# A three-layer graph network on one core: shorter layer starts, two pairs ahead, later waits for message stores

## The chip, the core and the metric

The kernel runs on one core of a Trainium2 chip. The metric is the device time of one execution in microseconds. Five engines work from queues of their own and wait for each other by semaphores: PE (matrix products), DVE and ACT (element-wise work), POOL (here almost only gathers) and SP (here only a queue that issues DMA transfers). Copies between HBM and the on-chip memory run on 16 DMA engines.

## What is computed

`x` has 100000 rows of 128 values; 25000 edges `src`, `dst` are sorted by `dst`. The output is `x` plus a three-layer network of relu(layernorm(`x`)):

```python
def _sage_conv(x, src, dst, Wl, bl, Wr):
    agg = _mean_agg(x, src, dst, x.shape[0])      # mean of x[src] over the edges into each dst
    return agg @ Wl.T + bl + x @ Wr.T
def _batch_norm(x, gamma, beta):
    mu = jnp.mean(x, axis=0)
    var = jnp.mean(jnp.square(x - mu), axis=0)
    return (x - mu) * jax.lax.rsqrt(var + EPS) * gamma + beta
...
h = jax.nn.relu(_batch_norm(_sage_conv(h, src, dst, Wl0, bl0, Wr0), gamma0, beta0))   # 128 -> 256
h = jax.nn.relu(_batch_norm(_sage_conv(h, src, dst, Wl1, bl1, Wr1), gamma1, beta1))   # 256 -> 256
h = _sage_conv(h, src, dst, Wl2, bl2, Wr2)                                            # 256 -> 128
return jax.nn.log_softmax(h, axis=-1)
```

The batch norm needs sums over all 100000 rows, so a layer can only be scaled when the one before is complete.

## The kernel before

Layer one, two and three are `l = 0, 1, 2`. A **block** is 256 nodes (391 blocks); a **pair** is 256 edges (98 pairs, about one for every four blocks). For a pair POOL gathers the source rows (`gather`, L623 to L635, two indirect DMAs into `edge_rows`), PE transposes them (`turn`, L732, into `ps_m`), ACT applies the scale of the layer before, `scale_c` and `shift_c`, with relu (`copy_hT`, L861), PE multiplies by `Wl`, ACT or DVE divides by the count and writes the message into `y_sb`, and SP stores it to `y` in HBM (`store_messages`, L523). For a block SP loads its rows, two blocks at a time (`load_rows`, L465), and a **window**, the 128 rows of `y` from its first edge on (`load_window`, L547). PE turns the rows and adds the window's rows, chosen by a 0/1 matrix `sel`, to the product with `Wr`. ACT copies the result out and squares it (`z_sq`), DVE adds the squares up (`sums`, L1164), and SP stores the block. Layer three has a log-softmax in their place and loads `x` again on POOL.

A window must not be loaded before the messages it may hold have landed in HBM. That is what `messages_stored` (L527, its wait's end shows at L528) is for: SP waits there for the landing of a pair's store.

The order is a table of step numbers. A stage `(offset, fn)` does block `i` at step `n = i - offset`, a pair stage pair `i` at step `n = 4i - offset`; at each step an engine goes through its stages in the order of the list, and it stands still at any wait. The steps up to 11 and the last ones are unrolled with constant `i`; the rest is a loop over 12 steps. The start of a layer is thus what pairs have to do at negative steps. For SP:

```python
AHEAD = 3
WINDOW = [6, 5, 13]
STORE = [AHEAD * EVERY + w + 2 for w in WINDOW]     # EVERY = 4
passes(sp, apart, [(0, STORE[l], store_messages), (None, AHEAD * EVERY + WINDOW[l], messages_stored)],
       lambda with_more: [two((10, 8, 10)[l], load_rows), ... WINDOW[l], load_window ..., two(0, store_blocks)], all_stored)
```

So a pair's store is issued at `4i - STORE` and awaited two steps later, and block `4i`'s window comes when pairs up to `i + 3` have landed. Gathers, transposes, products and messages of the pairs have offsets relative to `STORE`.

Each layer is one of two arms of a branch (`passes`, L415); with this data it is always the second, the common loop. Between two layers (L796 to L810 on PE, L1216 to L1242 on DVE) PE sums the moments over partitions into `ps_m[0]`, DVE and ACT turn them into scale and shift (`s_bn_ready`), and DVE clears the accumulators. POOL waits for all stores of the layer before (L617 to L620), PE and ACT wait for `s_bn_ready` (L715, L828), each ahead of the branch.

Of the kernel before, what the change touches and what calls it, by code (L numbers as in the profile page):

```python
# [8 lines left out]
ALU = mybir.AluOpType  # L9
# [8 lines left out]
def gnn_kernel(nc, x, src, dst, Wl0, bl0, Wr0, gamma0, beta0, Wl1, bl1, Wr1, gamma1, beta1, Wl2, bl2, Wr2, out):  # L18
# [12 lines left out]
    U = 6  # L31
# [4 lines left out]
    AHEAD = 3  # L36
# [21 lines left out]
    with ExitStack() as ctx:  # L58
# [264 lines left out]

        META_SORTED = 3
# [8 lines left out]
        WINDOW = [6, 5, 13]  # L333

        STORE = [AHEAD * EVERY + w + 2 for w in WINDOW]
# [229 lines left out]
        def _(pool):  # L565
# [49 lines left out]
            for l in range(3):  # L615
                e = edge[l]
                if l > 0:  # L617

                    for c in range(U // 2):
                        pool.wait_ge(node[l - 1].stored[c], node[l - 1].all_moved(c))  # L620
                source = x if l == 0 else z_dram[l - 1]

                def gather(i, u, t, v, w):  # L623


# [3 lines left out]
                    pool.tensor_copy(idx_ring[:, u, :], src_col[:, bass.ds(i * 2, 2)]).then_inc(e.idx, 1)  # L629
                    pool.wait_ge(e.idx, i + 1)  # L630
                    pool.sem_inc(s_gate_pool, 1)
                    for a in range(2):
                        pool.indirect_dma_start(out=edge_rows[:, u, a * K_IN[l]:(a + 1) * K_IN[l]], out_offset=None, in_=source,  # L633
                                                in_offset=bass.IndirectOffsetOnAxis(ap=idx_ring[:, u, a:a + 1], axis=0),
# [31 lines left out]
        def _(pe):  # L666
# [46 lines left out]
            for l in range(3):  # L713
                W = K_OUT[l]
                if l > 0:  # L715
                    pe.wait_ge(s_bn_ready, l)

                def stages(r, kind, with_more=False):
                    def turn(i, u, t, v, w):

                        q = filled(i) if kind == "n" else P
                        if l == 0:
                            pe.wait_ge(r.rows, i + 1)
                            pe.wait_ge(r.rows_act, i + 1)
# [69 lines left out]
                if l < 2:  # L794

                    pe.wait_ge(node[l].acc, BLOCKS)  # L796
                    pe.wait_ge(edge[l].summed, PAIRS)
                    pe.wait_ge(s_h_sum, l + 1)
                    for c in range(2):
                        for a in range(2):  # L800
                            pe.matmul(ps_m[0][:, c:c + 1], acc_y[:, a, c * P:(c + 1) * P], ones[:, 0:1],
                                      start=(a == 0), stop=False, skip_group_check=True)
                        for k in range(CH[l]):
                            pe.matmul(ps_m[0][:, c:c + 1], wT[:, 2 * l + 1, k, c * P:(c + 1) * P], h_sum[:, k:k + 1],
                                      start=False, stop=(k == CH[l] - 1), skip_group_check=True)
                    for c in range(2):
                        for j in range(2):
                            mm = pe.matmul(ps_m[0][:, 2 + c:3 + c], acc_sq[:, j * W + c * P:j * W + (c + 1) * P],
                                           ones[:, 0:1], start=(j == 0), stop=(j == 1), skip_group_check=True)
# [5 lines left out]
        def _(act):  # L815
# [10 lines left out]
            for l in range(3):  # L826
                W = K_OUT[l]
                if l > 0:  # L828
                    act.wait_ge(s_bn_ready, l)

                act.preload_act_table_set("sqrt_and_others" if l < 2 else "natural_log_exp_and_others")

                def stages(r, kind):
# [80 lines left out]
                if l < 2:  # L914
                    act.wait_ge(s_bn, 6 * (l + 1) + 6 * l)
# [5 lines left out]
        def _(dve):  # L921
# [135 lines left out]
            for l in range(3):  # L1057
                W = K_OUT[l]

                def stages(r, kind, with_more=False):  # L1060
# [92 lines left out]
                    def message_sums(i, u, t, v, w):  # L1153

                        dve.wait_ge(r.out, i + 1)
                        after(dve, r.summed, i, 1)
# [109 lines left out]
```

## Time and profile before

| what | value |
|---|---|
| median of 3 runs | 3171.28 us (3168.85 to 3175.16) |
| profiled execution, its own time | 3175.07 us |
| span of its instructions | 3173.4 us |
| busy in the span: PE, DVE, ACT, POOL | 2903.6, 2751.3, 2786.5, 1103.0 us |
| last group of moment matmuls begins, end of layers one and two | 1048.3 and 2187.3 us |
| DMA | 824.72 MB, mean 260 GB/s |

Times in the rows are counted from the span's start. "Busy" leaves out register, branch, semaphore and DMA-issuing instructions; SPq and POOLq are the queues' own instructions. In the chain of waits, "issue" is time in which an engine waited for nothing that the profile shows.

### The profile page before, as it was taken

The page shows a single profiled execution, that of the slowest core. Times are in us where ns is not written, and L with a number is a line of the kernel's source. Part 1 is how long each engine was busy: PE and PEld are TensorE (multiplying, and loading weights), DVE is VectorE, ACT ScalarE, POOL GpSimd, SP SyncE. Part 2 cuts the span into 40 slices and gives each one's busy share as a digit, 9 for nine tenths or more (in the row PEclk, how much of TensorE's full clock was granted, in tenths as well). Part 3 has the DMA queues.
Part 4 walks back from the last instruction along what each step waited for, and adds up shares of the span by engine and source line. Part 5 has one row for each costly group of instructions (what it writes and reads, how often), then busy time and mean ns, then how long its engine had stood idle before and what let it go on. Part 6 is the DMA issues. An engine that isn't in the chain of part 4 may idle for free.

```text
span 3173.4 us, 100430 instructions
## 1 busy us (share of the span) xinstructions
PE 2903.6 (91%) x21392; PEld 2712.9 (85%) x21393; DVE 2751.3 (87%) x9676; ACT 2786.5 (88%) x8719; POOL 1103.0 (35%) x1105
## 2 busy tenths in 40 slices
PE   1899999999999799999999999997998988998888
PEld 0677777777777699999999999996998888888888
DVE  3899999999999599999999999996777777777777
ACT  0899999999999599999999999995898988888888
POOL 2322222222220344444444444412343334333331
PEclk8899999999999899999999999998999999999999
DMA  1688888888888588888998899885999999999998
GB/s 40 203 256 257 256 255 260 256 259 255 258 262 255 182 278 279 278 280 278 282 279 280 281 280 281 279 270 160 287 294 277 281 277 280 280 284 278 284 277 258
DMA packets 613212, 824.72 MB, mean 260 GB/s; under 512 B 56870, under 2 KB 384804, under 8 KB 613092
## 3 DMA queue, kind: packets, MB, share of 16 engines
q1 hardware_dynamic: 572164, 707.54, 71.4%
q0 software_dynamic: 40928, 115.88, 13.2%
q8 instruction: 39, 0.64, 0.1%
q14 instruction: 81, 0.66, 0.1%
HBM read 502.24 MB, written 320.96 MB: 259 GB/s over the span
## 4 chain that ended last, share of the span: by engine, by line
PE 54%; DMA 19%; SPq 10%; issue 8%; ACT 4%; DVE 4%; POOL 1%; ACTq 0%; DVEq 0%; POOLq 0%
PE ps_z L770 17%; DMA y<-y_sb 12%; PE ps_t L732 8%; PE ps_z L778 8%; PE ps_z L751 7%; PE ps_z L747 6%; PE ps_m L770 4%; SPq L546 4%; SPq L465 3%; DMA win<-y 3%; DMA rows_in<-z 3%; SPq L547 2%; PE ps_m L732 2%; PE ps_m L778 2%; ACT y_sb L873 1%
## 5 line engine op out<-in xcount | busy, mean ns | idle before, releaser
L861 ACT ACTIVATE n_hT<-ps_t,shift_c,scale_c 128x256 f32<-128x256 f32 x1564 | 836.0, 567 | 161.9 <-PE ps_t L732 158.4
L778 PE MATMUL ps_z<-wT,n_hT 128*128 128x128 f32 (+1 forms) x4692 | 821.8, 312 | 0.2 <-ACT n_hT L861 0.2
L778 PEld LDWEIGHTS ps_z<-wT,n_hT 128*128 128x128 f32 x4692 | 683.4, 193 | 42.4 <-ACT n_hT L861 0.6
L633 POOL DMA_INDIRECT edge_rows<-z,idx_ring x392 | 572.6, 1461 | 241.0 <-POOL idx_ring L629 167.3
L751 PE MATMUL ps_z<-win,sel 128*128 128x256 f32 (+1 forms) x3128 | 648.1, 330 | 0.0
L629 POOL COPY idx_ring<-src_col 128x2 int32 (+1 forms) x294 | 176.0, 599 | 1186.9 <-DVE e_h_rows L1091 515.7
L732 PE MATMUL ps_t<-ident,rows_in 128*128 128x128 f32 x3128 | 476.9, 275 | 86.2 <-DMA rows_in<-z 85.4
L1164 DVE TENSOR_TENSOR acc_sq<-acc_sq,z_sq 128x512 f32<-128x512 f32 (+1 forms) x782 | 529.4, 677 | 6.5 <-ACT z_sq L884 6.1
L882 ACT ACTIVATE z_sb<-ps_z 128x512 f32<-128x512 f32 (+1 forms) x782 | 478.5, 612 | 43.6 <-PE ps_z L770 33.2
L751 PEld LDWEIGHTS ps_z<-win,sel 128*128 128x128 f32 x3128 | 473.7, 192 | 24.6
L884 ACT ACTIVATE z_sq<-ps_z 128x512 f32<-128x512 f32 (+1 forms) x782 | 481.5, 616 | 0.0
L732 PEld LDWEIGHTS ps_t<-ident,rows_in 128*128 128x128 f32 x3128 | 362.3, 141 | 105.2 <-DMA rows_in<-z 84.9
L770 PE MATMUL ps_z<-w_lo,n_hT_hi 128*128 128x256 f32 x1564 | 443.4, 284 | 0.0
L770 PE MATMUL ps_z<-w_hi,n_hT_hi 128*128 128x256 f32 x1564 | 442.6, 283 | 0.0
L770 PE MATMUL ps_z<-w_hi,n_hT_lo 128*128 128x256 f32 x1564 | 442.1, 283 | 0.0
L1172 DVE TENSOR_TENSOR w_raw<-ps_z,bias 128x256 f32<-128x256 f32 x391 | 165.9, 424 | 226.1 <-PE ps_z L778 212.5
L1136 DVE TENSOR_SCALAR sel<-node_of_col,block_base,win 128x256 f32<-128x256 f32 x782 | 318.6, 407 | 34.0 <-DMA win<-y 32.2
L465 POOL DMA_DIRECT2D w_raw<-in_x x195 | 144.6, 742 | 478.2 <-DVE z_sb L1195 462.8
L891 ACT ACTIVATE z_sq<-w_raw,neg_max 128x128 f32<-128x128 f32 (+1 forms) x782 | 304.8, 396 | 0.0
L770 PEld LDWEIGHTS ps_z<-w_lo,n_hT_hi 128*128 128x128 f32 x1564 | 298.6, 191 | 0.0
L770 PEld LDWEIGHTS ps_z<-w_hi,n_hT_lo 128*128 128x128 f32 x1564 | 298.2, 191 | 0.0
L770 PEld LDWEIGHTS ps_z<-w_hi,n_hT_hi 128*128 128x128 f32 x1564 | 297.9, 190 | 0.2
(174 smaller groups left out, 6296.1 us busy)
## 6 DMA issues: line engine op xcount, KB each, us to landing
z<-z_sb SPq DMA_DIRECT2D x390, 512.0 KB
rows_in<-z SPq DMA_DIRECT2D x390, 512.0 KB
win<-y SPq DMA_DIRECT2D x782, 128.5 KB
y<-y_sb SPq DMA_DIRECT2D x196, 257.0 KB, 4.4
rows_in<-in_x SPq DMA_DIRECT2D x195, 256.0 KB
w_raw<-in_x POOLq DMA_DIRECT2D x195, 256.0 KB
out_dram<-z_sb SPq DMA_DIRECT2D x195, 256.0 KB
win<-y SPq DMA_DIRECT2D x391, 64.5 KB
```

The lines of the kernel that those rows point to most:

```text
L465: eng.dma_start(*((there, here) if store else (here, there))).then_inc(s, 16)
L633: pool.indirect_dma_start(out=edge_rows[:, u, a * K_IN[l]:(a + 1) * K_IN[l]], out_offset=None, in_=source, in_offset=bass.IndirectOffsetOn ...
L732: mm = pe.transpose(ps[:, (2 * c + j) * P:(2 * c + j) * P + q], a, ident[0:q, 0:q])
L751: pe.matmul(ps[0:q, j * W:(j + 1) * W], sel[:, v, j, 0:q], win[:, u, 0:W], start=(j == 0), stop=False, skip_group_check=True)
L770: mm = pe.matmul(ps[0:q, j * W:(j + 1) * W], h[:, p, c, j, 0:q], wt[:, side, c, 0:W], start=(kind == "e" and j == 0 and c == 0 and h is hi ...
L778: mm = pe.matmul(ps[0:q, j * W:(j + 1) * W], r.hT_sb[:, v, c, j, 0:q], wT[:, 2 * l + (kind == "n"), c, 0:W], start=(kind == "e" and j == 0 ...
L861: ins = act.activation(r.hT_sb[:, v, c, :, 0:q], a, ACT.Relu, bias=shift_c[:, l - 1, c:c + 1], scale=scale_c[:, l - 1, c:c + 1], accum_out ...
L882: act.activation(z_sb[0:q, u, :], ps_z[v][0:q, :], ACT.Copy).then_inc(r.out, 1)
L884: act.activation(z_sq[0:q, v, :], ps_z[v][0:q, :], ACT.Square).then_inc(r.sq, 1)
L891: ins = act.activation(z_sq[0:q, v, j * COUT:(j + 1) * COUT], t_sb[0:q, u, j, :], ACT.Exp, bias=neg_max[0:q, u, j:j + 1], accum_out=exp_su ...
L1136: ins = dve.tensor_scalar((sel_r if SPLIT[l] else sel)[:, v, :, :], node_of_col[:, :, :], block_base[:, bass.ds(i, 1)], win[:, u, W:W + 1] ...
L1164: dve.tensor_tensor(acc_sq[0:q, :], acc_sq[0:q, :], z_sq[0:q, v, :], ALU.add).then_inc(r.acc, 1)
```

## The change

Five edits. (1) `AHEAD` is 2 and the last window offset 11: block `4i`'s window needs pairs up to `i + 2`. A store is awaited four steps after its issue (`w + 4`), so `STORE` goes from 20, 19, 27 to 18, 17, 23 and `messages_stored` from 18, 17, 25 to 14, 13, 19. (2) POOL's wait for the stores of the layer before moves from ahead of the branch to the first gather; PE's and ACT's wait for the scale to the first edge transpose (which waits only until DVE has read the moments) and the first `copy_hT`. (3) Where `i` is a constant, a gather reads its indices in `src_col` and not from a copy. (4) The moment matmuls stand in the order in which their inputs come, each group behind its own wait, and the sum over `h_sums` ahead of the last block's squares. (5) DVE's arithmetic for the scale takes ten steps to `shift_c` and not eleven with two memsets among them; the accumulators are cleared behind it, after layer one only.

```diff
-    AHEAD = 3
+    AHEAD = 2
...
-        WINDOW = [6, 5, 13]
-        STORE = [AHEAD * EVERY + w + 2 for w in WINDOW]
+        WINDOW = [6, 5, 11]
+        STORE = [AHEAD * EVERY + w + 4 for w in WINDOW]
...
-                if l > 0:
-                    for c in range(U // 2):
-                        pool.wait_ge(node[l - 1].stored[c], node[l - 1].all_moved(c))
...
                 def gather(i, u, t, v, w):
+                    if l > 0 and isinstance(i, int) and i == 0:
+                        for c in range(U // 2):
+                            pool.wait_ge(node[l - 1].stored[c], node[l - 1].all_moved(c))
...
+                    if isinstance(i, int):
+                        pool.sem_inc(e.idx, 1)
+                        index = [src_col[:, 2 * i + a:2 * i + a + 1] for a in range(2)]
+                    else:
+                        pool.tensor_copy(idx_ring[:, u, :], src_col[:, bass.ds(i * 2, 2)]).then_inc(e.idx, 1)
+                        pool.wait_ge(e.idx, i + 1)
+                        pool.sem_inc(s_gate_pool, 1)
+                        index = [idx_ring[:, u, a:a + 1] for a in range(2)]
...
-                if l > 0:
-                    pe.wait_ge(s_bn_ready, l)
...
+                        if kind == "e" and l > 0 and isinstance(i, int) and i == 0:
+                            pe.wait_ge(s_bn, BN_STEPS * (l - 1) + BN_MOMENTS)
                         ps = r.turns[v % len(r.turns)]
...
-                    pe.wait_ge(node[l].acc, BLOCKS)
                     pe.wait_ge(edge[l].summed, PAIRS)
-                    pe.wait_ge(s_h_sum, l + 1)
                     for c in range(2):
                         for a in range(2):
                             pe.matmul(ps_m[0][:, c:c + 1], acc_y[:, a, c * P:(c + 1) * P], ones[:, 0:1],
...
+                    pe.wait_ge(s_h_sum, l + 1)
+                    for c in range(2):
                         for k in range(CH[l]):
...
+                    pe.wait_ge(node[l].acc, BLOCKS)
                     for c in range(2):
                         for j in range(2):
...
-                if l > 0:
-                    act.wait_ge(s_bn_ready, l)
                 act.preload_act_table_set("sqrt_and_others" if l < 2 else "natural_log_exp_and_others")
...
+                        if kind == "e" and l > 0 and isinstance(i, int) and i == 0:
+                            act.wait_ge(s_bn_ready, l)
                         act.wait_ge(r.turned, i + 1)
...
+                        if isinstance(i, int) and i == BLOCKS - 1:
+                            dve.wait_ge(r.hT, BLOCKS)
+                            dve.tensor_reduce(h_sum[:, 0:CH[l]], h_sums[:, 0:CH[l], :], AX_X, ALU.add).then_inc(s_h_sum, 1)
                         dve.wait_ge(r.sq, i + 1)
...
-                    step(dve.tensor_scalar(T(1), ps_m[0][:, 2:4], 1.0 / N, None, ALU.mult))
                     step(dve.tensor_tensor(T(2), T(0), T(0), ALU.mult))
-                    step(dve.tensor_tensor(T(3), T(1), T(2), ALU.subtract))
+                    step(dve.scalar_tensor_tensor(out=T(3), in0=ps_m[0][:, 2:4], scalar=1.0 / N, in1=T(2), op0=ALU.mult, op1=ALU.subtract))
...
-                    step(dve.memset(acc_y[:, :, :], 0.0))
-                    step(dve.memset(acc_sq[:, :], 0.0))
                     dve.tensor_tensor(shift_c[:, l, :], T(9), bet, ALU.add).then_inc(s_bn_ready, 1)
+                    if l == 0:
+                        dve.memset(acc_y[:, :, :], 0.0).then_inc(s_bn, 1)
+                        dve.memset(acc_sq[:, :], 0.0).then_inc(s_bn, 1)
```

What this makes of the instruction order stands at three places. First, PE from the moment matmuls of layer two to the first transpose of layer three (`e_loaded0`: the first pair's rows; the row behind the branch reads the same in both arms). Before, then now:

```order
L801 MATMUL ps_m<-ones,acc_y 128x1 [waits s_h_sum,e1_summed,n1_acc]
L801 MATMUL ps_m<-ones,acc_y 128x1
L804 MATMUL ps_m<-h_sum,wT 128x1 x2
L801 MATMUL ps_m<-ones,acc_y 128x1 x2
L804 MATMUL ps_m<-h_sum,wT 128x1 x2
L808 MATMUL ps_m<-ones,acc_sq 128x1 x4
L415 COMPARE_AND_BRANCH [waits s_bn_ready]
L732 MATMUL ps_m<-ident,edge_rows 128x128 [waits e_loaded0]
```

```order
L806 MATMUL ps_m<-ones,acc_y 128x1 [waits e1_summed]
L806 MATMUL ps_m<-ones,acc_y 128x1 x3
L811 MATMUL ps_m<-h_sum,wT 128x1 [waits s_h_sum]
L811 MATMUL ps_m<-h_sum,wT 128x1 x3
L816 MATMUL ps_m<-ones,acc_sq 128x1 [waits n1_acc]
L816 MATMUL ps_m<-ones,acc_sq 128x1 x3
L419 COMPARE_AND_BRANCH
L739 MATMUL ps_m<-ident,edge_rows 128x128 [waits s_bn,e_loaded0]
```

The branch has lost its wait, and the wait for `n1_acc` has moved behind the first two groups. POOL's branch (`n_stored0` to `n_stored2`: the block stores) has lost its wait to the first gather in the same way, and the copies into `idx_ring` ahead of the gathers are gone there.

Second, SP at the start of layer three (`e2_out`: a message is ready; `e_stored0` to `e_stored2`: message stores landed, taken in turn). Before, then now:

```order
L523 DMA y<-y_sb 128x2x129 [waits e2_out]
L523 DMA y<-y_sb 128x2x129 [waits e_stored0,e2_out]
L523 DMA y<-y_sb 128x2x129 [waits e_stored1,e2_out]
L523 DMA y<-y_sb 128x2x129 [waits e_stored2,e2_out]
L546 TENSOR_LOAD start_line [waits e_stored0]
...
L547 DMA win<-y 128x129
...
L465 DMA rows_in<-z 128x2x512
```

```order
L527 DMA y<-y_sb 128x2x129 [waits e2_out] x2
L527 DMA y<-y_sb 128x2x129 [waits e_stored0,e2_out]
L527 DMA y<-y_sb 128x2x129 [waits e_stored1,e2_out]
L550 TENSOR_LOAD start_line [waits e_stored2]
...
L551 DMA win<-y 128x129
L469 DMA rows_in<-z 128x2x512
```

Four landings ahead of the first window have become three, the second store no longer waits for the first, and one window, not three windows and a fifth store, stands ahead of the first row load.

Third, SP in the loop of layer three, from one message store on (`n2_turned`, `n2_out`, `n2_prod`: a block's transpose, output, product is done). Before, then now:

```order
L523 ISA [waits e2_out]
L523 DMA y<-y_sb 128x2x129
...
L547 DMA win<-y 128x129
...
L465 ISA [waits n2_turned]
L465 DMA rows_in<-z 128x2x512
...
L465 ISA [waits n2_out]
L465 DMA out_dram<-z_sb 128x2x256
L527 ISA
L436 REGISTER_ALU [waits e_stored1]
```

```order
L527 ISA [waits e2_out]
L527 DMA y<-y_sb 128x2x129
L531 ISA
L440 REGISTER_ALU [waits e_stored2]
L550 ISA [waits n2_prod]
...
L551 DMA win<-y 128x129
```

Before, the wait came half a period behind the store and meant that store. Now it stands right behind a store and means the one before it.

## Rows read from the trace of the kernel before

**Rows 1.** Stretches: us, busy PE, PEld, DVE, ACT, POOL, PE clock, DMA share, GB/s.

```profile
110.00:1040.00 930.00, 883.52 (x4421) 731.48 (x4420) 875.25 (x4178) 901.83 (x2866) 220.51 (x261) 1.00 0.82 256
1100.00:2170.00 1070.00, 1070.00 (x9112) 1070.00 (x9111) 1069.70 (x2568) 981.75 (x2751) 450.85 (x263) 1.00 0.89 279
2247.00:3120.00 873.00, 786.17 (x6796) 765.75 (x6795) 654.98 (x2414) 767.06 (x2681) 335.20 (x439) 0.99 0.94 282
```

**Rows 2.** SP's waits at L528, layer two, then three: us, times, longest.

```profile
SPq L528 <- DMA y<-y_sb: 3.9, 12, 0.6
...
SPq L528 <- DMA y<-y_sb: 81.6, 76, 2.5
```

**Rows 3.** Line L523 in layer three: issue time in ns, first and last start.

```profile
L523 SPq DMA_DIRECT2D y<-y_sb x90: 390/390/485, 2247.1 to 3119.8; - x90
```

**Rows 4.** Chain of waits, 2400 to 2700 us by line; one landing in it.

```profile
by line: DMA y<-y_sb 48.0%; SPq L546 12.8%; issue 12.0%; SPq L465 9.4%; SPq L547 8.5%; DMA rows_in<-z 5.5%; SPq L523 1.0%; PE ps_z L778 0.9%; PE ps_t L732 0.8%; PE ps_z L751 0.4%; SPq L403 0.4%; SPq L436 0.4%; SPq L522 0.3%; SPq L528 0.2%; 
...
2599.87 5.99 DMA y<-y_sb
```

**Rows 5.** All engines' waits in layer three, 2240 to 3150 us.

```profile
PE ps_t L732 <- DMA rows_in<-z: 78.2, 84, 2.8
```

**Rows 6.** Chain of waits at the start of layer two: start us, us, what.

```profile
1046.39 2.50 issue
...
1054.31 3.37 issue
...
1072.23 3.73 DMA y<-y_sb
...
1076.04 0.39 SPq L465
...
1082.68 0.37 SPq L547
...
1084.29 6.01 DMA win<-y
...
1091.33 1.23 PE ps_z L747 x4
```

**Rows 7.** Chain of waits at the start of layer three.

```profile
2193.06 4.17 issue
...
2218.48 4.86 DMA rows_in<-z
```

**Rows 8.** POOL's timeline, start of layer two: start us, us, instruction, idle before.

```profile
1051.46 1.00 POOL L633 DMA_INDIRECT edge_rows<-z,idx_ring  x1 [0.30 <-issue]
1052.47 0.19 POOL L629 COPY idx_ring<-src_col 128x2 int32<-128x2 int32 x1
1053.54 1.02 POOL L633 DMA_INDIRECT edge_rows<-z,idx_ring  x1 [0.88 <-POOL idx_ring L629]
```

**Rows 9.** PE's timeline between layers one and two.

```profile
1046.14 0.58 PE L801 MATMUL ps_m<-ones,acc_y 128*128 128x1 f32 x4 [2.45 <-DVE h_sum L1227]
...
1048.26 1.84 PE L808 MATMUL ps_m<-ones,acc_sq 128*128 128x1 f32 x8
```

**Rows 10.** DVE's timeline between layers one and two.

```profile
1044.83 0.69 DVE L1164 TENSOR_TENSOR acc_sq<-acc_sq,z_sq 80x512 f32<-80x512 f32 x1 [1.03 <-ACT z_sq L884]
...
1052.67 0.48 DVE L1240 MEMSET acc_y<- 128x512 f32 x1 [0.17 <-DVE bn_tmp L1239]
...
1053.85 0.16 DVE L1242 TENSOR_TENSOR shift_c<-bn_tmp,cols_in 128x2 f32<-128x2 f32 x1
```

**Rows 11.** DVE's timeline, start of layer three: the fourth pair's message.

```profile
2209.16 0.61 DVE L1108 TENSOR_SCALAR y_sb<-ps_m,inv_col 128x128 f32<-128x128 f32 x2
```

**Rows 12.** Chain of waits at the start of layer one.

```profile
94.44 3.44 DMA edge_rows<-in_x,idx_ring
```

**Rows 13.** Stretches of 10 us in layer three, columns as in rows 1.

```profile
2240.00:2250.00 10.00, 9.36 (x85) 9.17 (x84) 7.96 (x30) 9.12 (x34) 5.14 (x7) 1.00 0.98 299
...
3140.00:3150.00 10.00, 10.00 (x93) 10.00 (x92) 9.38 (x34) 9.84 (x39) 1.42 (x2) 1.00 1.01 331
```

More of the change, by code:

```diff
@@ L322, in gnn_kernel @@
         S_CONST = 17
+        BN_MOMENTS = 3
+        BN_VAR = 4
+        BN_STEPS = 11
         META_SORTED = 3
@@ L801, in _ @@
                             pe.matmul(ps_m[0][:, c:c + 1], acc_y[:, a, c * P:(c + 1) * P], ones[:, 0:1],
-                                      start=(a == 0), stop=False, skip_group_check=True)
+                                      start=(c == 0 and a == 0), stop=False, skip_group_check=True)
+                    pe.wait_ge(s_h_sum, l + 1)
+                    for c in range(2):
                         for k in range(CH[l]):
                             pe.matmul(ps_m[0][:, c:c + 1], wT[:, 2 * l + 1, k, c * P:(c + 1) * P], h_sum[:, k:k + 1],
-                                      start=False, stop=(k == CH[l] - 1), skip_group_check=True)
+                                      start=False, stop=False, skip_group_check=True)
+                    pe.wait_ge(node[l].acc, BLOCKS)
                     for c in range(2):
@@ L808, in _ @@
                             mm = pe.matmul(ps_m[0][:, 2 + c:3 + c], acc_sq[:, j * W + c * P:j * W + (c + 1) * P],
-                                           ones[:, 0:1], start=(j == 0), stop=(j == 1), skip_group_check=True)
+                                           ones[:, 0:1], start=False, stop=(c == 1 and j == 1), skip_group_check=True)
                     mm.then_inc(s_bn_pe, 1)
@@ L1155, in message_sums @@
                         dve.wait_ge(r.out, i + 1)
+                        if l == 1 and isinstance(i, int) and i == 0:
+                            dve.wait_ge(s_bn, BN_STEPS)
                         after(dve, r.summed, i, 1)
@@ L1161, in sums @@
                         q = filled(i)
+                        if isinstance(i, int) and i == BLOCKS - 1:
+                            dve.wait_ge(r.hT, BLOCKS)
+                            dve.tensor_reduce(h_sum[:, 0:CH[l]], h_sums[:, 0:CH[l], :], AX_X, ALU.add).then_inc(s_h_sum, 1)
                         dve.wait_ge(r.sq, i + 1)
+                        if l == 1 and isinstance(i, int) and i == 0:
+                            dve.wait_ge(s_bn, BN_STEPS)
                         after(dve, r.acc, i, 1)
@@ L1225, in _ @@
                     T = lambda c: bn_tmp[:, c, :]
-                    dve.wait_ge(node[l].hT, BLOCKS)
-                    dve.tensor_reduce(h_sum[:, 0:CH[l]], h_sums[:, 0:CH[l], :], AX_X, ALU.add).then_inc(s_h_sum, 1)
                     dve.wait_ge(s_bn_pe, l + 1)
                     step(dve.tensor_scalar(T(0), ps_m[0][:, 0:2], 1.0 / N, None, ALU.mult))
-                    step(dve.tensor_scalar(T(1), ps_m[0][:, 2:4], 1.0 / N, None, ALU.mult))
                     step(dve.tensor_tensor(T(2), T(0), T(0), ALU.mult))
-                    step(dve.tensor_tensor(T(3), T(1), T(2), ALU.subtract))
+                    step(dve.scalar_tensor_tensor(out=T(3), in0=ps_m[0][:, 2:4], scalar=1.0 / N, in1=T(2), op0=ALU.mult, op1=ALU.subtract))
                     step(dve.tensor_scalar(T(4), T(3), 0.0, None, ALU.max))
                     step(dve.tensor_tensor(T(6), T(0), bias, ALU.add))
+                    step(dve.tensor_tensor(T(8), bias, T(6), ALU.subtract))
                     dve.wait_ge(s_bn_sqrt, l + 1)
@@ L1237, in _ @@
                     step(dve.tensor_tensor(scale_c[:, l, :], T(7), gam, ALU.mult))
-                    step(dve.tensor_tensor(T(8), bias, T(6), ALU.subtract))
                     step(dve.tensor_tensor(T(9), T(8), scale_c[:, l, :], ALU.mult))
-                    step(dve.memset(acc_y[:, :, :], 0.0))
-                    step(dve.memset(acc_sq[:, :], 0.0))
                     dve.tensor_tensor(shift_c[:, l, :], T(9), bet, ALU.add).then_inc(s_bn_ready, 1)
+                    if l == 0:
+                        dve.memset(acc_y[:, :, :], 0.0).then_inc(s_bn, 1)
+                        dve.memset(acc_sq[:, :], 0.0).then_inc(s_bn, 1)
 _INS = ['x', 'src', 'dst', 'L0_gnn_Wl0', 'L0_gnn_bl0', 'L0_gnn_Wr0', 'L0_gnn_gamma0', 'L0_gnn_beta0', 'L0_gnn_Wl1',
```

10 lines of the change are left out of this document (3 added, 7 removed).

## The prediction

> **What bounds the kernel now.** I read the busy time by stretch first, then the waits of SP's queue, then the chain of waits, then the three layer starts instruction by instruction.
>
> The stretch table [rows 1] separates the layers. In layer two PE is busy for the whole 1070.00 us, and in layer one ACT for 901.83 of 930.00. Neither loop can gain from an earlier transfer. In layer three no engine is full (PE 786.17, ACT 767.06 of 873.00), although the DMA share is highest, 0.94. Something between the engines paces it.
>
> SP's waits name it [rows 2]. At L528, `messages_stored`, SP waits for a message store to land: 3.9 us in layer two, but 81.6 us in 76 waits in layer three. The store group [rows 3] counts 90 message stores from 2247.1 to 3119.8: 89 periods of 9.81 us, one for four blocks. In the chain [rows 4] the landing of `y` takes 48.0% of a 300 us stretch; a single one lasts 5.99 us. So a period is a landing (5 to 6 us) and then some 4 us of SP issues, up to the next store. Because SP is stalled, row loads go out late, and PE waits 78.2 us in 84 pieces for `rows_in` [rows 5], once a period: the same loss, seen from PE.
>
> The starts of the layers are the other loss, and they are chains of latencies. Layer two [rows 6]: the last store of layer one has landed by 1046.39, yet POOL does nothing for 2.50 us. The first edge rows land at 1054.31, yet PE starts 3.37 us later. SP waits for one message store after another (the third lands in 3.73 us), sends the first row load at 1076.04 and the first window load at 1082.68, and the second window takes 6.01 us, so that PE runs steadily only from 1091.33. Layer three [rows 7] loses 4.17 us at PE, and its first rows leave at 2218.48.
>
> **The change, part by part.**
>
> *Waits at first use.* POOL's wait for the stores and PE's wait for the scale stood on the branch into the layer's code; now each stands on the first gather and the first transpose. The idle 2.50, 3.37 and 4.17 us [rows 6, 7] lie between the end of such a wait and the first instruction behind the branch. POOL now branches long before: 2.50 us less ahead of the first gather. PE branches after its moment matmuls.
>
> The Trainium skill says the same of branches ("Runtime: NRT & Kernel Launch", Instruction fetch mechanics): a taken branch to code that is not held makes the engine wait for a fetch. It speaks against part of the saving, since DVE and ACT still branch after the scale's arithmetic: by it a start would gain about 1 us less than by the gather alone, which the row bound for DVE below takes in by itself.
>
> *Indices read in place.* In the unrolled start a gather loses its copy (0.19 us) and the 0.88 us behind it, and keeps a gap like the 0.30 us between two gathers [rows 8]: 0.19 + 0.88 - 0.30 = 0.77, say 0.7 us a pair. Inside the loop the copy stays, and POOL is idle there anyway (335.20 of 873.00 busy [rows 1]).
>
> *Moments as they come.* The matmuls of the message sums and of `h_sum` (1046.14 to 1048.26, 2.1 us) run while the last block's squares are being added; only the last group (1.84 us) stays behind them [rows 9]. The sum over `h_sums` moves ahead of that addition, where DVE idles. Two memsets (1052.67 to 1053.85, 1.2 us) leave the path to `shift_c` [rows 10], one scaling is merged, one subtraction goes under ACT's square root. The scale, ready at 1054.01, comes some 4 us earlier; that is worth nothing alone, since edge rows are needed too. They landed at 1054.31 and now land 2.50 + 0.7 = 3.2 us earlier, at about 1051.1; PE's branch behind 1047.5 (squares added by 1045.5 [rows 10], plus 1.84), with 3.4 to 4.2 us, ends at 1051 to 1052. So the first transpose moves from 1057.68 to about 1052, 5.5 us, and in layer three, where 4.17 us is spent, some 6.5. What is late next is DVE: its scale at about 1050, its memsets (1.2) and a branch priced as on the other engines (2.5 to 4.2) end at 1053.7 to 1055.4, and ACT hands it the first pair at about 1054. That is why I take 5.5 and not 6.
>
> *Fewer pairs first, stores awaited later.* Before the first row load SP had to see the third store landed in layers one and two; now only the second. The first window needed four landed stores and needs three. Two steps lay between a store and its wait; four lie there now, so a store and the wait for the one before it stand together.
> - Layer two: the third store would leave at 1072.23 - 5.5 = 1066.7, the rows right behind it (1067, against 1076.04), and the first window after its landing, at 1071.2 against 1082.68. All behind that moves by 11.5. One edge pair fewer is done in the idle start and comes back in a loop where PE is full: a transpose group of 0.44 and a product group of 1.44 us, 1.9. Gain 9.6, I take 10; the ends are 5.5 (only the transpose's shift arrives) and 13 (the 6.01 us window also lands sooner).
> - Layer three: the rows wait for the fourth pair's message (2209.16 + 0.61 = 2209.8 [rows 11], 6.5 earlier: 2203.3), then a window: about 2204.4 against 2218.48, 14. Less one pair, 1.3: I take 12; ends 6.5 and 14.
> - Layer one: the start hangs on the ninth pair's gather (94.44 [rows 12]), which eight savings of 0.7 move by 5.6. One pair of ACT's work, some 2 us, comes back. I take 4; ends 1 and 6.
>
> The three starts give 26 us; ends 13 and 33.
>
> *The loop of layer three.* A landing of 6 us against a wait now 9 us after the store: SP's 81.6 us stall goes [rows 2]. Other limits bound what is won. PE's own busy time allows 873.00 - 786.17 = 87; the stall itself 81.6. Below, nothing: if the DMA engines at a share of 0.94 could not move more, the stall would only change its place. The trace shows short stretches in this layer that do more [rows 13]: 299 GB/s at a share of 0.98, and 331 at 1.01, the latter without message stores, with PE at 9.36 and 10.00 us of 10. Nearest to the loop is the first, with a message store, windows, rows and outputs in it. At 299 instead of 282 GB/s [rows 1] the same bytes need 873 x (1 - 282/299) = 50 us less. I take 50, and keep 0 and 81.6.
>
> Loops one and two: nothing. The edge stages move by two steps of four against blocks whose loads repeat every two, so each meets the same neighbours, and PE and ACT are full.
>
> **The sum.** The profiled execution took 3175.07 us (span 3173.40). Less 26 and 50: 3099. The median of the runs shown, 3171.28, lies 3.8 below that execution: 3095.
>
> **The rivals.**
> 1. *SP's stall was all there was in layer three.* The stretch at 331 GB/s speaks for it; against it, that lasts ten microseconds, and SP's own issues fill nearly 9 us of a period (873.00 less the stall leaves 791, 8.9 each). Then 80 instead of 50, with starts of 30: 3171 - 110 = 3061.
>
>    The Trainium skill takes this side ("Perfetto Trace Analysis", Identifying the Most-Contended Engine): the busy share of 16 DMA engines misleads, and HBM throughput should be judged instead. With the some 358 GB/s a core of "DMA: Bandwidth & Descriptors" (Specifications), 282 leaves room for all of it, and the sum by that would be this rival's; no row here shows more than 331.
> 2. *The DMA engines are the bound.* The share of 0.94 speaks for it, and that landings are longer here than the 3 to 4 us of the starts. If they reach only 0.96, layer three gains 873 x (1 - 0.94/0.96) = 18 us: 3171 - 26 - 18 = 3127.
> 3. *The waits move but the idle time stays*, because the first instructions of a layer are late whether or not the branch was early. Then each start loses the 2.5 to 4 us again, some 10 in all, with the loop as forecast: 3105. Against it: the idle time follows exactly the branch, at both layers and on two engines.
> 4. *Slower: the rows land too late in layer three.* Their load leaves when the transpose five blocks back is done, so five steps of 2.45 us, 12.3 us, are there. If without the stall so much is under way that row landings and SP's lag exceed that, PE waits longer than today. At 13.7 us the step would be 2.74, the period 10.96, and 89 periods cost 1.15 x 89 = 102: with the starts' 26, 3171 + 76 = 3247. It decides from a landing of 12.3 us on. The row load of layer three's start lands in 4.86 us [rows 7], the stretches above at 299 to 331 GB/s kept PE supplied, and the first window's 6.01 us is the longest in the rows.
>
> **How the numbers follow.** Chances: the forecast 0.47, rival 1 0.20, rival 2 0.22, rival 3 0.08, rival 4 0.03. The time is the forecast's, 3095. The range takes in the first three rivals and the ends of the terms: below 3171 - 33 - 82 = 3056; above, starts of 13 and a loop of 15, 3143. Some 2 in 10 stay outside. What can be told from no change is 0.2%, 6 us; even the weakest sum of terms, 13 + 0, is beyond that, so slower is rival 4, and same is 0.04 for starts that give back what they win.
>
> **What would show it.** In the changed profile the wait for `y` at SP's L532 (L528 now) in layer three should be a few microseconds, periods between message stores about 9.2 us with some 300 GB/s, and PE's waits for `rows_in` less than half. At the starts: POOL's first gather within 1.2 us of the last store's landing, no copies before the loop, PE's first transposes about 5.5 and 6.5 us earlier after the last block, first row loads some 9 and 14. Layers one and two must keep their busy shares. I am wrong if the 81.6 us come back as another wait of SP (for outputs or transposes) or as row landings of 8 us and more, and if the idle time behind the branches is still there with the wait gone.

## The result, and the profile after

The changed kernel takes 3081.31 us (median of 4 runs, 3079.88 to 3081.79), the kernel before on the same chip 3170.07: a ratio of 0.9721, 95% interval 0.9705 to 0.9736. It is faster by some 89 us. The forecast was 3095, the range 3056 to 3143.

The profiled execution took 3079.88 us and spans 3078.1, which is 95.3 less than the span of before. To see where they went, I take the last store of `z` that each layer issues as its end: SP's timeline in the kernel before (columns: start, duration, instruction),

```profile
1044.34 0.34 SPq L461 DMA_DIRECT2D z<-z_sb  x1
...
2181.68 0.34 SPq L461 DMA_DIRECT2D z<-z_sb  x1
```

and in the changed kernel:

```profile
1043.59 0.34 SPq L465 DMA_DIRECT2D z<-z_sb  x1
...
2174.44 0.34 SPq L465 DMA_DIRECT2D z<-z_sb  x1
```

Layer one gained 0.75 us, layer two 6.5 (1137.34 to 1130.85), layer three 88.0 (991.7 to 903.7). These sum up to the 95.3 us of the two profiled executions; the medians lie 88.8 us apart, because the profiled execution of before (3175.07 us) lies 5 us above its median. The stretches of the changed kernel, columns as in [rows 1]:

```profile
110.00:1040.00 930.00, 879.25 (x4415) 728.71 (x4415) 875.91 (x4172) 899.97 (x2861) 217.42 (x255) 1.00 0.83 256
1100.00:2165.00 1065.00, 1065.00 (x9070) 1065.00 (x9069) 1064.71 (x2555) 977.67 (x2741) 437.85 (x258) 1.00 0.91 278
2225.00:3025.00 800.00, 765.56 (x6782) 754.60 (x6781) 649.83 (x2409) 758.83 (x2678) 341.76 (x436) 1.00 0.99 307
```

Loops one and two are as they were. In layer three PE is busy for 95.7% of the stretch, against 90.1% in [rows 1], and 307 GB/s move instead of 282, at a DMA share of 0.99. The message stores there, to hold against [rows 3]:

```profile
L527 SPq DMA_DIRECT2D y<-y_sb x91: 389/396/845, 2226.4 to 3032.7; - x91
```

That is 90 periods of 8.96 us, where there were 89 of 9.81: 0.85 x 89 = 76 us. The other 12 of layer three's 88 lie in its start. Who waits now, in the stretch 2225 to 3025 (us, times, longest; SP's own queue first, then all engines):

```profile
SPq L469 <- DVE z_sb L1209: 16.8, 38, 1.4
SPq L469 <- PE ps_t L739: 2.5, 7, 0.6
```

```profile
PE ps_m L739 <- DMA edge_rows<-z,idx_ring: 32.9, 50, 2.1
```

SP's wait for `y` [rows 2] is not in the list any more, nor is PE's wait for `rows_in` [rows 5]. A new one is: PE waits 32.9 us in 50 pieces for gathered edge rows, nearly all of the 34.4 us that it idles. The chain of waits (2400 to 2700 us, as in [rows 4]) says the same; its longest pieces are such landings:

```profile
by line: DMA edge_rows<-z,idx_ring 27.7%; PE ps_z L785 15.9%; issue 15.1%; PE ps_t L739 8.2%; PE ps_z L758 8.0%; PE ps_m L785 4.8%; PE ps_m L739 4.1%; POOL edge_rows L640 3.1%; ACT z_sq L898 3.1%; ACT n_hT L868 2.8%; DVE z_sb L1209 2.2%; PO
...
2597.98 6.45 DMA edge_rows<-z,idx_ring
```

The chain at the start of layer two, to hold against [rows 6]:

```profile
1043.59 1.97 DMA z<-z_sb
...
1046.58 0.34 POOL edge_rows L640
...
1047.89 4.51 DMA edge_rows<-z,src_col
...
1065.99 4.64 DMA y<-y_sb
...
1071.63 6.42 DMA win<-y
```

The branch's idle time is gone: POOL's first gather leaves 1.0 us after the last block's store has landed, and PE's first transpose starts when the second gather has landed:

```profile
1052.44 1.11 PE L739 MATMUL ps_m<-ident,edge_rows 128*128 128x128 f32 x4 [6.57 <-DMA edge_rows<-z,src_col]
```

But the second gather takes 4.51 us, and the first window 6.42. In the kernel before, the same first window left at 1082.68 [rows 6], and DVE had it at 1084.87, after 2.19 us (DVE's timeline, in brackets the idle time before and what ended it):

```profile
1084.87 0.30 DVE L1135 CAST win_hi<-win 128x256 fp32r<-128x256 f32 x1 [2.39 <-DMA win<-y]
```

The start of layer three, from the timeline of the changed kernel, to hold against [rows 7]:

```profile
2177.43 1.00 POOL L640 DMA_INDIRECT edge_rows<-z,src_col  x1 [96.78 <-issue]
...
2182.52 0.69 PE L739 MATMUL ps_m<-ident,edge_rows 128*128 128x128 f32 x2 [5.59 <-DMA edge_rows<-z,src_col]
...
2196.92 0.43 SPq L469 DMA_DIRECT2D rows_in<-z  x1
```

The first rows leave 22.48 us after the layer's last store, where it was 36.80 (2218.48 - 2181.68): 14.3 earlier.

### The profile page after: what moved, and what is told of

It is laid out like the page before. It is cut to its first block, busy times and chain, and to the rows that moved or that the text cites. A ratio compares the mean times of both kernels' runs of the same rounds, so it can differ in the third digit from the quotient of the medians.

```text
span 3078.1 us, 100496 instructions
## 1 busy us (share of the span) xinstructions
PE 2875.3 (93%) x21392; PEld 2696.5 (88%) x21393; DVE 2748.1 (89%) x9672; ACT 2778.2 (90%) x8719; POOL 1087.0 (35%) x1057
## 4 chain that ended last, share of the span: by engine, by line
PE 50%; DMA 8%; issue 4%; ACT 2%; DVE 2%; POOL 1%; POOLq 0%; SPq 0%; DVEq 0%; ACTq 0%
PE ps_z L777 18%; PE ps_t L739 8%; DMA edge_rows<-z,idx_ring 6%; PE ps_z L785 6%; PE ps_z L754 6%; PE ps_m L777 5%; PE ps_z L758 3%; PE ps_m L739 3%; PE ps_m L785 2%; ACT z_sq L898 1%; ACT n_hT L868 1%; POOL edge_rows L640 1%; DMA edge_rows<-z,src_col 1%; DVE z_sb L1209 1%; DVE acc_sq L1178 0%
## 5 line engine op out<-in xcount | busy, mean ns | idle before, releaser
L640 POOL DMA_INDIRECT edge_rows<-z,idx_ring x330 | 495.6, 1502 | 206.6 <-POOL idx_ring L635 143.5
L635 POOL COPY idx_ring<-src_col 128x2 int32 x246 | 166.5, 677 | 902.7 <-DVE e_h_rows L1098 484.0
L739 PE MATMUL ps_t<-ident,rows_in 128*128 128x128 f32 x3128 | 470.2, 273 | 6.4 <-DMA rows_in<-z 6.3
```

What stands on the lines that cost most here:

```text
L739: mm = pe.transpose(ps[:, (2 * c + j) * P:(2 * c + j) * P + q], a, ident[0:q, 0:q])
```

## The experiments

Theory after the result: the gain is the loop of layer three, it comes from the distance between a message store and its wait alone, and what stops its period at 8.96 us is the load on the DMA engines. The rivals: the order of windows and pairs freed the loop; or the limit is the latency of the gather and not the load. Kernels were run in three sets, each on one chip, where the kernel before took 3149.52, 3149.30 and 3181.14 us; so ratios and differences are taken within a set. The first two agree closely enough to be read together.

**The store distance alone** (first set), in the kernel before:

```diff
-        STORE = [AHEAD * EVERY + w + 2 for w in WINDOW]
+        STORE = [AHEAD * EVERY + w + 4 for w in WINDOW]
```

> The kernel before, with only the distance between a message store and its wait raised from two steps to four; AHEAD stays 3, the windows, the scale and the gather indices stay as before. Theory: this distance alone frees SP in layer three, so nearly the whole gain of the loop (90 periods of 8.96 us instead of 9.81, some 76 us) comes with it: about 70 us less (60 to 80), some 3100 us, and SP's wait for y in layer three falls from 81.6 us to a few. Rival A, the order of windows and pairs (AHEAD 2, WINDOW 11) is what frees the loop: within 10 us of before. Rival B, the DMA engines allow no more than 299 GB/s: 50 us less or fewer.

Measured: 3086.76 us, 0.9807 of before (0.979 to 0.9823), 62.8 us less, as expected. In the stretch 2300 to 2950 SP no longer waits for `y`, and its waits and the busy times are close to those of the changed kernel:

```profile
SPq L465 <- DVE z_sb L1195: 12.2, 27, 0.6
SPq L465 <- PE ps_t L732: 4.3, 12, 1.2
```

```profile
2300.00:2950.00 650.00, 620.52 (x5492) 611.01 (x5491) 525.89 (x1952) 615.17 (x2167) 280.78 (x360) 1.00 0.98 306
```

Rival A falls: with AHEAD 3 and WINDOW 13 the loop runs at 306 GB/s. So does rival B, which allowed 299. The edit also moves gathers, transposes and products two steps ahead, since their offsets hang on `STORE`. That is not what frees the loop. The gather of pair `i` stands at step `4i - STORE - 11`: `4i - 40` here and `4i - 32` in the next two runs, the same one of every four steps, yet the loop is fast here and slow there.

**All but the store distance** (first set): the changed kernel with

```diff
-        STORE = [AHEAD * EVERY + w + 4 for w in WINDOW]
+        STORE = [AHEAD * EVERY + w + 2 for w in WINDOW]
```

> The changed kernel, with only the distance between a message store and its wait put back to two steps. Theory: the gains of the starts stay (0.75 + 6.5 + 15, some 22 us; 16 to 28) and the loop of layer three loses its gain: about 3149 us, SP's wait for y in layer three again 70 to 85 us. Rival A (the order of windows and pairs frees the loop): 80 us less than before or more, about 3090.

Measured: 3120.70 us, 0.9908 (0.9891 to 0.9924), 28.8 us less, just above the expected 16 to 28; rival A falls again. SP's wait for `y` is back, 44.3 us in 650. In the same stretch it is 57.0 us in the profile of the kernel before, which was not taken in these sets, and 46.8 in the kernel with indices alone (second set, below):

```profile
SPq L532 <- DMA y<-y_sb: 44.3, 52, 1.8
```

**Fewer pairs first, alone** (first set), in the kernel before:

```diff
-    AHEAD = 3
+    AHEAD = 2
-        WINDOW = [6, 5, 13]
+        WINDOW = [6, 5, 11]
```

> The kernel before, with only AHEAD 2 for 3 and layer three's WINDOW 11 for 13; store distance two steps, waits, moments and indices as before. Theory: the starts of layers two and three gain what does not wait for the earlier transposes, some 4 us and 8 us, and the loop nothing: 8 to 15 us less, about 3160, with SP's wait for y in layer three still 70 to 85 us. Rival A: 60 us less or more. Rival C, fewer pairs cost what they gain, since the pairs skipped come back in full loops: within 6 us of before.

Measured: 3134.04 us, 0.9951 (0.9934 to 0.9968), 15.5 us less, with SP's wait at 45.1 us in 650. A little above the expected 8 to 15; the loop keeps its wait. Rivals A and C fall.

**Waits at first use and order of the moments, alone** (second set), shown as what is put back into the changed kernel:

```diff
-    AHEAD = 2
+    AHEAD = 3
-        WINDOW = [6, 5, 11]
+        WINDOW = [6, 5, 13]
-        STORE = [AHEAD * EVERY + w + 4 for w in WINDOW]
+        STORE = [AHEAD * EVERY + w + 2 for w in WINDOW]
...
-                    if isinstance(i, int):
-                        pool.sem_inc(e.idx, 1)
-                        index = [src_col[:, 2 * i + a:2 * i + a + 1] for a in range(2)]
-                    else:
-                        pool.tensor_copy(idx_ring[:, u, :], src_col[:, bass.ds(i * 2, 2)]).then_inc(e.idx, 1)
...
+                    pool.tensor_copy(idx_ring[:, u, :], src_col[:, bass.ds(i * 2, 2)]).then_inc(e.idx, 1)
...
```

> The kernel before, with only the waits at first use, the order of the moments and the memsets behind the scale; AHEAD 3, WINDOW 13, store distance two steps and the index copies stay. Theory: PE's first transposes of layers two and three move by 4 to 6 us, the rest of each start follows by 3 to 6, the loops keep their pace: 6 to 13 us less than before, ratio 0.996 to 0.998. Rival: the first instructions of a layer are late whether or not the branch was early: within 3 us of before.

Measured: 3140.04 us, 0.9973 (0.9962 to 0.9985), 9 us less, as expected. Its timeline at the start of layer two:

```profile
1031.53 0.34 SPq L465 DMA_DIRECT2D z<-z_sb  x1
...
1036.12 1.00 POOL L635 DMA_INDIRECT edge_rows<-z,idx_ring  x1 [0.30 <-issue]
...
1040.15 1.12 PE L734 MATMUL ps_m<-ident,edge_rows 128*128 128x128 f32 x4 [5.84 <-DMA edge_rows<-z,idx_ring]
```

PE's first transpose stands 8.62 us behind the layer's last store; before it was 13.34 (1057.68 - 1044.34), in the changed kernel 8.85 (7.96 in the second set). So this part alone brings nearly the whole shift of the transpose, with the index copies still there. Which of its two halves does it, the waits or the moments, no run separates.

**Indices in place, alone** (second set): the kernel before with the branch for Python's integers in `gather`, the copy kept for the loop:

```diff
+                    if isinstance(i, int):
+                        pool.sem_inc(e.idx, 1)
+                        index = [src_col[:, 2 * i + a:2 * i + a + 1] for a in range(2)]
+                    else:
+                        pool.tensor_copy(idx_ring[:, u, :], src_col[:, bass.ds(i * 2, 2)]).then_inc(e.idx, 1)
...
```

> The kernel before, with only the gather indices of the unrolled starts read in place. Theory: 0.7 us a pair of POOL's time, but the gathers then meet the ring of three and the landings: layer one gains 0 to 2 us at its end, layers two and three up to 1.5 us each: 0 to 5 us less than before, which three rounds may not tell from nothing. Rival: the ninth gather sets layer one's start, so eight savings arrive in full: 6 us or more.

Measured: 3147.22 us, 0.9994 (0.9981 to 1.0008): no change that can be told. The rival, 6 us or more, begins where the interval ends (0.9981 is 6 us), so it is unlikely and not quite excluded. The chain at its start of layer two shows what stands in the way there: the second gather has landed at 1045.12, and PE, whose branch still waits for the scale (ready at 1044.62), starts 3.90 us later.

```profile
1042.37 2.76 DMA edge_rows<-z,src_col
1045.12 3.90 issue
1049.02 1.13 PE ps_m L737 x4
```

The transpose stands 13.62 us behind the layer's last store (1035.40), where it was 13.34.

**The changed kernel again** (second set).

> The changed kernel, unaltered, beside the same runs of the kernel before as the two runs above and the one below, so that differences of a few microseconds can be told on one chip: 0.972 of before. Theory of additive parts: the store distance alone gave 0.9807, all but it 0.9908, so both together 0.9716.

Measured: 3073.20 us, 0.9763 (0.9746 to 0.9781), 76.1 us less. The parts are not additive: the product of the two halves is 0.9717, and 62.8 + 28.8 is 15 us more than 76.1. By layers they lie in layer three (the kernel with indices alone stands for the kernel before, which has no profile in these sets): from layer two's last store to the end it takes 980.0 us in the kernel with indices alone, 912.7 with the store distance alone (67.3 less), 956.9 with all but it (23.1 less) and 906.4 with both (73.6 less). About 8 us of it were a faster loop in the kernel without the distance (a period of 9.57 us against 9.66), which the distance makes moot. The rest, that the start's gain shrinks from some 15 to 6 us once the loop is full, was not isolated.

**The gather of layer three one step earlier** (first set; repeated in the third), in the changed kernel:

```diff
-                passes(pool, apart, [(0, STORE[l] + (21 if l == 0 else 11), gather)], pool_stages)
+                passes(pool, apart, [(0, STORE[l] + (21, 11, 12)[l], gather)], pool_stages)
```

> The changed kernel, with only the gather of layer three issued one step earlier (12 steps ahead of the store instead of 11, so it stands before the step's load of x on POOL and not behind it). In the changed kernel PE's only idle time in the loop of layer three is 32.9 us in 50 waits for gathered edge rows, at a DMA share of 0.99 and 307 GB/s. Theory of latency: the gather leaves some 2 us earlier, these waits go, PE is full: 20 to 34 us less than the changed kernel, about 3054, at some 318 GB/s. Rival D, the DMA engines are full at a share of 0.99: within 8 us of the changed kernel, the 32.9 us come back as longer landings or as waits for rows_in.

Measured: 3055.25 us, 0.9701 (0.9684 to 0.9717), that is 18 us less than the changed kernel's 3073.20 in the second set. Stretch and PE's waits, 2300 to 2950:

```profile
2300.00:2950.00 650.00, 630.77 (x5596) 622.45 (x5595) 539.16 (x1989) 626.55 (x2210) 280.56 (x367) 1.00 1.00 312
```

```profile
PE ps_t L739 <- DMA rows_in<-z: 18.5, 29, 1.5
```

In the changed kernel POOL's timeline shows the load of `x`, which waited for DVE, and the gather right behind it:

```profile
2504.00 0.74 POOL L469 DMA_DIRECT2D w_raw<-in_x  x1 [3.33 <-DVE z_sb L1209]
...
2505.95 1.07 POOL L640 DMA_INDIRECT edge_rows<-z,idx_ring  x1 [0.87 <-POOL idx_ring L635]
```

One step earlier the gather goes ahead of that load. The wait for gathered rows is gone, and more than half of its time has come back as a wait for `rows_in`, whose longest landings in the chain of 2400 to 2700 are 7.0 to 7.6 us, at 312 GB/s. Neither theory is right alone: POOL's place for the gather cost some 18 us, and behind it stands the load.

> The changed kernel with layer three's gather one step earlier, as before in this study, beside the same runs of the kernel before as AHEAD 1: 0.970 of before.

Measured in the third set: 3066.58 us, 0.9646 (0.9627 to 0.9665), a larger gain than the expected 0.970, on a chip where the kernel before is 1% slower.

**One load of layer three narrower** (second set), in the changed kernel:

```diff
-                        two_blocks(pool, x, x_in, CIN, i, u, n.x[u // 2])
+                        if isinstance(i, int):
+                            two_blocks(pool, x, x_in, CIN, i, u, n.x[u // 2])
+                        else:
+                            there = x[bass.ds(i * NODES, 2 * NODES), :].rearrange("(b p j) f -> p b (j f)", b=2, j=2)
+                            pool.dma_start(x_in[0:16, u:u + 2, 0:2 * CIN], there[0:16, :, :]).then_inc(n.x[u // 2], 16)
```

> The changed kernel, where layer three's loop loads only the first 16 of 128 partitions of x for the residual (the other rows of the residual are left out: they keep the values of an earlier block); number of transfers, waits and arithmetic as in the changed kernel. That is 40 of 246 MB less in the loop, 16%. Theory: the share of 0.99 at 307 GB/s is what makes gathers land in 5.4 us and more; with less to move they land in 4 to 5 us, PE's 32.9 us in 50 waits for edge rows go, the DMA share falls to some 0.87: 20 to 34 us less than the changed kernel. Rival: the gather's landing is POOL's and the queue's latency and not the load on the engines: within 8 us of the changed kernel, the waits stay.

Measured: 3045.93 us, 0.9674 (0.9657 to 0.9691), 27.3 us less than the changed kernel. The stretch 2225 to 3025, and PE's waits in it:

```profile
2225.00:3025.00 800.00, 792.28 (x6985) 781.70 (x6985) 691.40 (x2488) 779.33 (x2764) 312.47 (x440) 1.00 0.91 270
```

```profile
PE ps_m L743 <- DMA edge_rows<-z,idx_ring: 7.2, 12, 2.8
```

With fewer bytes, and the gather in its old place, the median landing of a gather falls from 5.3 us (the changed kernel on the same chip) to 4.6, and PE is busy for 792.28 of 800 us. The edit does two more things: POOL issues the narrow load in 0.55 us instead of 0.75, so a gather can leave 0.2 us earlier, and less stands ahead of the gather among POOL's own transfers. But the windows, which SP issues, land sooner too, in a median of 3.6 us instead of 4.9. So the load on all engines lengthens the landings of the changed kernel; how much of the gather's 0.7 us comes from POOL's own transfers alone was not separated.

**The same load narrower in the kernel before** (third set), by the same edit.

> The kernel before, where layer three's loop loads only the first 16 of 128 partitions of x for the residual (the rest of the residual is left out), store distance two steps as before. Theory: the message store's landing of 5.5 us, which SP waits out, is long because the DMA engines are busy at a share of 0.94; with 16% less to move it lands in 4.5 to 5 us, a period of four blocks falls by 0.5 to 1 us and the kernel by 45 to 90 us, ratio 0.971 to 0.986, with SP's wait for y well under half of the 57 us that it has in a stretch of 650 us. Rival: the landing is a latency that the load does not set: ratio above 0.995, the wait for y stays.

Measured: 3117.55 us, 0.9803 (0.9785 to 0.9821), 63.6 us less. SP's wait for `y`, and the chain (2400 to 2700):

```profile
SPq L528 <- DMA y<-y_sb: 22.8, 38, 1.4
```

```profile
by line: DMA y<-y_sb 29.0%; issue 14.3%; SPq L546 14.1%; SPq L465 10.7%; SPq L547 9.7%; DMA rows_in<-z 5.7%; PE ps_z L782 4.2%; DMA edge_rows<-z,idx_ring 2.1%; PE ps_t L736 2.1%; PE ps_z L755 2.0%; SPq L523 1.9%; PE ps_m L736 0.7%; PE ps_m 
```

The median landing of a message store in that chain is 4.83 us, against 5.40 in the profiled kernel before, and the wait 22.8 us against 57.0. That profile was not taken in this set, but 22.8 is also half of the 46.8 us of the second set. The stall of the kernel before was a latency that the load sets in part, so there were two ways to attack it: fewer bytes, which here halve it, or a later wait, which takes it away. The change took the second.

**One pair ahead, with the earlier gather** (third set): the kernel of the earlier gather with

```diff
-    AHEAD = 2
+    AHEAD = 1
```

> The changed kernel with AHEAD 1 for 2 and layer three's gather one step earlier. Theory: each start waits for one message store fewer, some 3 us earlier at its first rows and windows; where the loop is full (PE in layer two, the DMA engines in layer three) the pair left out comes back with about 2 us: 0 to 5 us less than the earlier gather with AHEAD 2 (3055.25 us, 0.9701 of before), so 0.9685 to 0.9701. Rival: the chains of the starts are set by the first gathers and transposes and no longer by the stores: within 2 us of it, or slower by the pair.

Measured: 3057.90 us, 0.9616 (0.96 to 0.9633), 8.7 us less than with AHEAD 2 in the same set, more than expected; but the two intervals overlap, and the profiled executions span 3062.6 and 3062.9. Whether AHEAD 1 gains anything stays open. The earlier gather beats both kernels in any case.

## Why the prediction was right, and where it was not

The direction and the mechanism held; two sizes were off, in opposite directions. That the sum came within 14 us of the measured 3081 is partly luck: the starts gave less than forecast and the loop more.

*The loop of layer three, forecast 50, measured 76.* That SP's stall at `messages_stored` paces the loop, and that a wait four steps behind the store removes it, is shown by the two halves of the change. The step that failed is "Nearest to the loop is the first": the stretch at 299 GB/s was taken as what the loop could reach. The loop runs at 307 GB/s, and 312 with the earlier gather. A stretch of ten microseconds just ahead of the loop is no measure of the most that the engines move, and a share of 0.94 was not 6% of room: 9% more bytes went through at 0.99. Rival 2, priced by the share, was therefore too high at 3127. Rival 1's price of 80 was close, though not its reason: something other than SP does bind next, the gather's place behind POOL's load, and with it what rival 2 named, the DMA engines, at a higher rate (the earlier gather and the narrower load show it). The size also differs between sets: in the second the period falls from 9.66 us (indices alone) to 9.02, 57 us in 89 periods, nearer to the 50. The loop does not hold the 358 GB/s of the Trainium skill ("DMA: Bandwidth & Descriptors", Specifications), by which rival 1 had room for all: in the 650 us from 2300 to 2950 no run moves more than 313 GB/s, though single stretches of ten microseconds do pass 358 (365 GB/s in the changed kernel, 3040 to 3050).

*What I did not foresee* is the next wait. "Row landings of 8 us and more" or other waits of SP were named; it became the gathers. POOL issues a gather behind a load of `x`, which waits for DVE's output, and the narrow lead met landings of up to 6.45 us.

*Layer two, forecast 10, measured 6.5.* Counted from the layer's last store, the first rows leave 8.6 us earlier and the first window 10.3 earlier (28.04 us against 38.34), close to the 9 and 11.5 forecast. The step that failed is "All behind that moves by 11.5". The window then landed in 6.42 us instead of 2.19, so PE's first product moved by 6.1 (35.48 us against 41.54). In both kernels two row loads leave ahead of the first window and a third right behind it. But before, the window left 6.6 us behind the first of them, when PE already had its rows (1080.12); now it leaves 4.9 us behind, 1.7 us before PE has them (1073.37). The stretches of the two flights (changed kernel, then before), and that of the second window of before, which took 6.01 us [rows 6]; columns as in [rows 1], the DMA share last but one:

```profile
1071.63:1078.05 6.42, 2.64 (x12) 1.84 (x12) 0.43 (x1) 3.97 (x14) 0.48 (x1) 0.67 1.04 344
1082.68:1084.87 2.19, 2.19 (x15) 2.17 (x14) 0.00 (x1) 1.85 (x6) 1.81 (x2) 0.66 0.45 115
1084.29:1090.30 6.01, 3.53 (x28) 2.99 (x26) 1.89 (x5) 4.37 (x14) 0.79 (x1) 1.00 0.98 302
```

Both long flights fall into a DMA share of about 1, the short one into 0.45. That this crowding is the cause fits the rows; no run isolates it. (The prediction's rival 4 calls the 6.01 us the first window's; they are the second's.)

*The first transposes, forecast 5.5 and 6.5 us earlier, measured 4.5 and 7.5.* What is late next in layer two is not DVE, as I had it, but the second gather, 4.51 us against 2.85 in [rows 6, 8] (1051.46 to 1054.31). The scale was early enough: its last operation stands at 1047.69, the last group of moments took 1.05 us where 1.84 was assumed.

*The gather's copy.* 0.7 us a pair was right as POOL's time; gathers follow each other 1.30 us apart. But alone it is worth nothing that can be told: in layer two PE's branch ended later than the rows landed, and with that branch out of the way the first transpose stands 8.62 us behind the last store with the copies, and 8.85 and 7.96 without (the changed kernel in two sets).

*Layer one, forecast 4, measured 0.75.* Layer one's end lies between 1031.5 and 1046.3 us in the profiled executions of this study, so neither number can be told from nothing. The profile says why little is to be expected: the first windows leave 5.7 us earlier (92.92 against 98.60), but PE idles 5.71 us for ACT's `n_h_rows`, and its first transpose of a block starts at 98.76 against 100.09, only 1.3 us earlier.

*Layer three's start, forecast 12, measured 12* (88.0 less 76); its rows left 14.3 us earlier, as forecast (14).

The sum: starts of 19 instead of 26, a loop of 76 instead of 50. Rival 3 falls with the waits-alone kernel (9 us gained, the interval excludes nothing gained) and with the profile, where the idle time behind the waits is gone. Rival 4 needed landings of 12.3 us; the longest row landing seen in a chain is 9.35 (earlier gather, 2225 to 3025). The whole gain differs between chips as the loop's does: the kernel before moved between 3149 and 3181 us, and the changed kernel's gain was 89 us on one and 76 on another, where SP had less to wait for to begin with (46.8 us in 650 with indices alone, against 57.0).

## What to carry to other kernels

Where an engine that issues transfers waits for one of its own to land, look at what stands between the issue and the wait: moving the two apart costs a line and gave 63 of 76 us here. After that, ask which other landing is waited for with little lead; the gather's place in POOL's order was worth another 18. Here the busy share of the DMA engines did not tell how many bytes still fit: at 0.94 another 9% went through.

## What the runs showed of the hardware that was not expected

- With the same transfers the DMA share went from 0.94 to 0.99 and 1.00 while the rate went from 282 to 307 and 312 GB/s.
- Landings follow the load: with 16% fewer bytes a gather's median falls from 5.3 to 4.6 us, a window's from 4.9 to 3.6 and a message store's from 5.40 to 4.83 (the last from two sets), though their own size is unchanged.
- The second gather of layer two leaves 1.3 us behind the first in every kernel. It landed in 4.51 us in the changed kernel, in 3.61 in the same kernel in the second set and in 3.99 with the waits and moments alone, where the first gather starts 3.0 to 3.3 us after SP issues the layer's last store; in 2.85 in the kernel before and 2.76 with the indices alone, where it starts 5.7 to 5.8 us after. The copies of the index do not explain that; whether the earlier start does was not isolated.
- In the changed kernel the moment matmuls of layer one, which now follow PE's last products with 0.64 us of idle time at most, take 1.05 us for eight, at a granted clock of 1.00 (1042.7 to 1046 us), the higher of the two levels. Before, after an idle time of 2.45 us, eight took 1.84 [rows 9], at 0.57 (1046 to 1050.2 us), most of it at the lower level.
